# Fused edge convolution, attention and channel mixing on 8 cores: the join of pair sums moves from a DMA to GpSimd, the last strip's second convolution gives one tap a chunk from TensorE to VectorE, and the queues of four engines are reordered

## The chip, the cores and the metric

One Trainium2 chip with 8 NeuronCores runs the same program on each core, every core with 4 of the 32 images and no exchange between cores. The metric is device time in microseconds of the slowest core; the median of the runs counts.

## What is computed

x is (32, 256, 64, 64) in fp32, and so is everything else. Cut to what matters:

```python
edge = relu(bn(dwconv3x3(x, edge_w)))
att = sigmoid(relu(mean(x, (2, 3)) @ fc1_w.T) @ fc2_w.T)
fused = concatenate([x * att[:, :, None, None], edge], axis=1)        # 512 channels
out = bn(einsum('bchw,oc->bohw', fused, fusion_w) + fusion_b)         # "mix"
out = dwconv3x3(out, deform_w)                                        # "y"
out = bn(einsum('bchw,oc->bohw', out, balance_w) + balance_b)
return out * x
```

## The kernel before

Each core walks its 4 images in strips of 16 rows: 16 strips, k from 0 to 15 (LAST). The 256 channels are two chunks (c = 0, 1) of 128 partitions, and a strip of one chunk is 1024 columns. A product of the 1x1 convolutions has four quarters u: output chunk u // 2, half strip u % 2, each 512 columns in one of two PSUM banks (prod).

The stages of a strip, by helper name: **conv** (TensorE, L315, diagonal weights, or begin_acc1 on ScalarE, L555) begins the first 3x3 convolution in the accumulator acc1[c]; **conv1** (VectorE, L832) adds the other taps, the last into edge; **side1_out** (ScalarE, L581) computes one or two taps apart, which GpSimd joins (**join_side1**, L1009) and adds to edge (**add_side1**, L1022); **edge_out** (ScalarE, L566) is bn and relu. **w1** (TensorE, L384 from x, L398 from edge) is the first 1x1 convolution; **mix_out** (ScalarE, L593) takes each quarter out of prod. The second 3x3 convolution: **begin_acc2** (ScalarE, L617) starts the one accumulator acc2, which both chunks use in turn, **conv2** (VectorE, L860) adds three taps, the last into y, and **side_out** (ScalarE, L631) computes five further taps into four term tiles. GpSimd sums them: **sum_a** (L1032) adds tiles 2 and 3 to tiles 0 and 1 by an accumulating DMA; **sum_c** (L1042) adds tile 1 to tile 0, also by DMA; **sum_d** (L1052, tensor_tensor) adds the fifth tap; **finish_y** (L1062, tensor_tensor) adds the terms to y. **w2** (TensorE, L442) is the second 1x1 convolution and **times_x** (VectorE, L876) multiplies by x in place, out of which SyncE stores. **sum_x** (ScalarE, L544) sums x for the attention; at the first strip of an image **squeeze** and **excite** (TensorE), **hide** and **attend** (ScalarE) turn these sums into scales of w1's x half.

Every engine has one queue in program order, written out by hand: a function step(k), for k from 2 to 14, and lists ahead of it and behind it. In step(k) TensorE runs w1 of strip k, w2 of strip k - 2 and conv of strip k + 2, while VectorE runs conv1 of k + 1 and conv2 of k - 1. A helper called for a tap or strip that doesn't exist does nothing. Semaphores carry all dependencies: w2(k, 0) waits for y_ready of both chunks, a product waits until its prod bank is free (mix_out or times_x), side_out of tap 4 waits for sum_a of its chunk.

In strips 0 to 13 five side taps are used, four in strip 14 and two in strip 15, so sum_c runs for strips 0 to 14 and sum_d for 0 to 13. For strip 15 (LAST) the second convolution isn't begun by ScalarE: TensorE runs conv2 (L366) with the first PE2_COUNTS taps of PE2_ORDER in acc1[c], which is free by then, and VectorE adds the rest.

## Time and profile before

| | before |
|---|---|
| median of 3 runs | 437.89 us (437.75 to 438.03) |
| profiled execution, its own time | 437.66 us |
| its span, slowest core (core 1) | 435.9 us |
| spans of the eight cores | 434.9 to 435.9 us |
| TensorE's granted clock | 0.999 to 1.000 on every core |
| TensorE busy | 418.5 us, 96% |
| VectorE busy | 394.1 us, 90% |
| ScalarE busy | 376.1 us, 86% |
| GpSimd busy | 295.3 us, 68% |

The span runs from the first to the last instruction of a core; some 1.8 us of the execution's time lie around it. Busy shares are averages over a head (to about 90 us), twelve like steps and a tail (from about 384 us). In the profile PE is TensorE, DVE VectorE, ACT ScalarE, POOL GpSimd and SP SyncE; times of the rows are us from the span's start. A row of the timeline merges like instructions that follow each other (x4) and gives idle time ahead of them in brackets with what ended it.

### The profile page before, as it was taken

The page shows a single profiled execution, that of the slowest core. Times are in us where ns is not written, and L with a number is a line of the kernel's source. Part 1 is how long each engine was busy: PE and PEld are TensorE (multiplying, and loading weights), DVE is VectorE, ACT ScalarE, POOL GpSimd, SP SyncE. Part 2 cuts the span into 40 slices and gives each one's busy share as a digit, 9 for nine tenths or more (in the row PEclk, how much of TensorE's full clock was granted, in tenths as well). Part 3 has the DMA queues.
Part 4 walks back from the last instruction along what each step waited for, and adds up shares of the span by engine and source line. Part 5 has one row for each costly group of instructions (what it writes and reads, how often), then busy time and mean ns, then how long its engine had stood idle before and what let it go on. Part 6 is the DMA issues. An engine that isn't in the chain of part 4 may idle for free.

```text
span 435.9 us, 3750 instructions; the slowest of 8 cores (434.9 to 435.9 us)
## 1 busy us (share of the span) xinstructions
PE 418.5 (96%) x1036; PEld 184.3 (42%) x1036; DVE 394.1 (90%) x374; ACT 376.1 (86%) x430; POOL 295.3 (68%) x180
## 2 busy tenths in 40 slices
PE   2899999899999999999999999999999999999997
PEld 1344444344444444444444444444444444444442
DVE  4987799999999999999999999999999999955593
ACT  4676999999999999999999999999999889996200
POOL 1005366689669887879669887879669887885450
PEclk9999999999999999999999999999999999999999
DMA  7992474799879999898899999887857977798924
GB/s 180 272 337 85 97 144 96 142 236 213 183 210 200 233 245 245 192 239 208 180 200 210 239 242 247 190 205 144 203 123 166 222 145 194 147 224 179 173 113 177
DMA packets 19637, 83.67 MB, mean 192 GB/s; under 512 B 2448, under 2 KB 2464, under 8 KB 15776
## 3 DMA queue, kind: packets, MB, share of 16 engines
q0 software_dynamic: 8928, 48.24, 56.6%
q1 hardware_dynamic: 10688, 35.20, 23.9%
q8 instruction: 8, 0.13, 0.1%
q14 instruction: 13, 0.11, 0.1%
HBM read 18.42 MB, written 16.78 MB: 81 GB/s over the span
## 4 chain that ended last, share of the span: by engine, by line
PE 43%; ACT 25%; DVE 18%; issue 12%; DMA 2%; ACTq 0%; SPq 0%; DVEq 0%
PE ps_prod L442 13%; DVE ps_acc L832 10%; PE ps_prod L398 10%; PE ps_prod L384 10%; ACT terms L631 9%; PE ps_acc L315 6%; ACT unused L544 4%; ACT term L581 3%; DVE ps_acc L860 3%; PE ps_acc L366 3%; ACT mix L593 3%; ACT edge L566 2%; DVE xring L876 2%; ACT ps_acc L555 2%; ACT ps_acc L617 2%
## 5 line engine op out<-in xcount | busy, mean ns | idle before, releaser
L832 DVE SCALAR_TENSOR_TENSOR ps_acc<-xring,prm,ps_acc 128x1008 f32<-128x1008 f32 (+3 forms) x158 | 189.5, 1253 | 9.7 <-PE ps_acc L315 5.3
L631 ACT ACTIVATE terms<-mix,prm 128x1024 f32<-128x1024 f32 x152 | 165.8, 1139 | 0.0
L384 PE MATMUL ps_prod<-xring,w1x_att 128*128 128x512 f32 x256 | 120.6, 594 | 0.6 <-ACT mix L593 0.5
L398 PE MATMUL ps_prod<-edge,w1e 128*128 128x512 f32 x256 | 120.2, 592 | 0.0
L442 PE MATMUL ps_prod<-y,w_all 128*128 128x512 f32 x256 | 117.7, 595 | 1.1 <-ACT mix L593 1.1
L860 DVE SCALAR_TENSOR_TENSOR ps_acc<-mix,prm,ps_acc 128x1024 f32<-128x1024 f32 x66 | 84.6, 1283 | 11.1 <-ACT ps_acc L617 9.2
L1022 POOL TENSOR_TENSOR edge<-edge,term 128x1008 f32<-128x1008 f32 x30 | 65.5, 2183 | 37.7 <-DVE edge L832 35.5
L1062 POOL TENSOR_TENSOR y<-y,terms 128x1024 f32<-128x1024 f32 x32 | 80.7, 2522 | 11.6 <-DVE y L860 8.4
L1052 POOL TENSOR_TENSOR terms<-terms 128x1024 f32<-128x1024 f32 x28 | 73.1, 2610 | 4.3 <-DMA terms<-terms 3.6
L315 PE MATMUL ps_acc<-xring,diag 128*128 128x504 f32 (+1 forms) x152 | 73.3, 600 | 2.2 <-DVE edge L832 2.1
L384 PEld LDWEIGHTS ps_prod<-xring,w1x_att 128*128 128x128 f32 x256 | 48.2, 190 | 63.1 <-issue 58.3
L442 PEld LDWEIGHTS ps_prod<-y,w_all 128*128 128x128 f32 x256 | 47.8, 190 | 62.6 <-issue 49.5
L398 PEld LDWEIGHTS ps_prod<-edge,w1e 128*128 128x128 f32 x256 | 48.6, 190 | 60.8 <-issue 60.5
L1032 POOL DMA_DIRECT2D terms<-terms x32 | 28.3, 887 | 48.0 <-ACT terms L631 48.0
L593 ACT ACTIVATE mix<-ps_prod,bn 128x512 f32<-128x512 f32 x64 | 49.3, 771 | 11.7 <-PE ps_prod L398 7.2
L876 DVE SCALAR_TENSOR_TENSOR xring<-ps_prod,bn,xring 128x512 f32<-128x512 f32 x64 | 47.7, 747 | 12.5 <-PE ps_prod L442 12.5
L1009 POOL TENSOR_TENSOR term<-term 128x1008 f32<-128x1008 f32 (+1 forms) x15 | 35.3, 2355 | 22.6 <-ACT term L581 22.6
L581 ACT ACTIVATE term<-xring,prm 128x1008 f32<-128x1008 f32 (+1 forms) x45 | 50.6, 1125 | 0.0
L315 PEld LDWEIGHTS ps_acc<-xring,diag 128*128 128x128 f32 x152 | 28.8, 193 | 37.1 <-issue 33.6
L566 ACT ACTIVATE edge<-edge,bn 128x1024 f32<-128x1024 f32 x32 | 39.3, 1232 | 3.1 <-DVE edge L832 2.7
L860 DVE SCALAR_TENSOR_TENSOR y<-mix,prm,ps_acc 128x1024 f32<-128x1024 f32 x32 | 41.0, 1280 | 1.1
L832 DVE SCALAR_TENSOR_TENSOR edge<-xring,prm,ps_acc 128x1024 f32<-128x1024 f32 x32 | 40.8, 1275 | 0.2
(50 smaller groups left out, 166.2 us busy)
## 6 DMA issues: line engine op xcount, KB each, us to landing
terms<-terms POOLq DMA_DIRECT2D x30, 1024.0 KB, 7.2
xring<-in_x SPq DMA_DIRECT2D x32, 512.0 KB, 7.9
terms<-terms POOLq DMA_DIRECT2D x32, 512.0 KB, 6.2
out<-xring SPq DMA_DIRECT2D x30, 512.0 KB, 4.1
w1x_att<-in_w_t SPq DMA_DIRECT2D x4, 256.0 KB, 10.5
out<-xring SPq DMA_DIRECT2D x4, 256.0 KB, 2.4
w1e<-in_w_t SPq DMA_DIRECT2D x1, 256.0 KB, 13.6
w_all<-in_w_t SPq DMA_DIRECT2D x1, 256.0 KB, 15.1
```

The lines of the kernel that those rows point to most:

```text
L315: mm = nc.tensor.matmul(in_rows(acc1[c][:, at:at + rows * WIDTH])[:, :, col:col + cols], diag[:, c, n, :], x_rows(k, c, half * HALF_ROWS + ...
L384: mm = nc.tensor.matmul(prod[:, u % 2, :], w1x_att[:, (k // STRIPS) % 2, cc, (u // 2) * P:(u // 2 + 1) * P], x_half(k, 2 * cc + u % 2), st ...
L398: mm = nc.tensor.matmul(prod[:, u % 2, :], w1e[:, cc, (u // 2) * P:(u // 2 + 1) * P], edge[:, k % 2, cc, half * HALF:(half + 1) * HALF], s ...
L442: mm = nc.tensor.matmul(prod[:, u % 2, :], w2_all[:, cc, o * P:(o + 1) * P], y[:, k % 2, cc, half * HALF:(half + 1) * HALF], start=(cc == ...
L581: nc.scalar.activation(term1_rows(n, c, top), x_rows(k, c, top + dy, ROWS - top, max(0, dx), WIDTH - 1), ACT.Copy, scale=prm[:, at:at + 1] ...
L593: nc.scalar.activation(rows, in_rows(prod[:, u % 2, :]), ACT.Identity, bias=bn[:, 1, 2 + o:3 + o], scale=bn[:, 0, 2 + o:3 + o]).then_inc(m ...
L631: nc.scalar.activation(in_rows(terms[:, c, k % TERM_BUFS, TERM_HOME[n], :]), mix_rows(k, c, tap), ACT.Copy, scale=prm[:, at:at + 1]).then_ ...
L832: nc.vector.scalar_tensor_tensor(out=home, in0=x_rows(k, c, top + dy, rows, col + dx, cols), scalar=prm[:, at:at + 1], in1=acc, op0=ALU.mu ...
L860: nc.vector.scalar_tensor_tensor(out=in_rows(home), in0=mix_rows(k, c, tap), scalar=prm[:, at:at + 1], in1=in_rows(acc2_of(k, c)[:]), op0= ...
L1022: nc.gpsimd.tensor_tensor(strip, strip, term1_rows(0, c), ALU.add).then_inc(side1_added[c], 1)
L1052: nc.gpsimd.tensor_tensor(tiles[:, 0, :], tiles[:, 0, :], tiles[:, 2, :], ALU.add).then_inc(summed[c]["d"], 1)
L1062: nc.gpsimd.tensor_tensor(y[:, k % 2, c, :], y[:, k % 2, c, :], terms[:, c, k % TERM_BUFS, 0, :], ALU.add).then_inc(y_ready[c], 1)
```

## The change

sum_c becomes a tensor_tensor on GpSimd instead of an accumulating DMA, and in GpSimd's step it goes behind the two add_side1. The semaphore of sum_a is split by the parity of the strip (pairs_summed), with waits to match. PE2_COUNTS goes from (4, 4) to (3, 3): TensorE begins strip 15's second convolution with three taps a chunk, and VectorE adds four. The tap counts of the other strips are rewritten with the same values. The queues of TensorE, ScalarE, VectorE and GpSimd are reordered, in the step and in the lists ahead of it and behind it. Many added calls (taps 4 to 7 of conv2, sum_d of strip 14) name taps that don't exist and issue nothing. The diff, cut to its core; left out are the rest of the four lists ahead of the steps.

```diff
 
 
 PE_ORDER = [(0, 0), (0, -1), (1, -1), (1, 1)]
...
-PE_COUNTS = [(0,4), (4,2)] + [(2, 0)] * (TOTAL - 2)
+PE_COUNTS = [(0, 4)] + [(4, 2)] + [(2, 0)] * 14
 SIDE1 = [(0, 1), (-1, 1)]
-SIDE1_COUNTS = [(0, 0)] + [(1, 2)] * (TOTAL - 1)
+SIDE1_COUNTS = [(0, 0)] + [(1, 2)] * 15
 
 
 SIDE_ORDER = [(0, -1), (0, 1), (-1, -1), (-1, 1), (-1, 0)]
-SIDE_COUNTS = [(5, 5)] * (TOTAL - 2) + [(4, 4), (2, 2)]
+SIDE_COUNTS = [(5, 5)] * 14 + [(4, 4)] + [(2, 2)]
...
-PE2_COUNTS = (4, 4)
+PE2_COUNTS = (3, 3)
...
-        summed = [{name: sem(f"summed_{name}{c}") for name in "acd"} for c in range(CHUNKS)]
+        summed = [{name: sem(f"summed_{name}{c}") for name in "cd"} for c in range(CHUNKS)]
+
+        pairs_summed = [[sem(f"pairs_summed{c}_{parity}") for parity in (0, 1)] for c in range(CHUNKS)]
...
         def named_before(k, c, name):
-            step = 1 if name == "d" else 16
-            return step * sum(has_sum(j, c, name) for j in range(k))
+            return sum(has_sum(j, c, name) for j in range(k))
+
+        def pairs_before(k, c):
+            return 16 * sum(has_sum(j, c, "a") for j in range(k % 2, k, 2))
...
@@ -451,13 +455,13 @@
                 w1(k, 3)
                 w2(k - 2, 0)
                 w2(k - 2, 1)
+                w2(k - 2, 2)
                 conv(k + 2, 0, 0, 0)
-                w2(k - 2, 2)
                 conv(k + 2, 0, 1, 0)
+                conv(k + 2, 1, 0, 0)
                 squeeze(k + 1)
-                conv(k + 2, 1, 0, 0)
+                conv(k + 2, 1, 1, 0)
                 w2(k - 2, 3)
-                conv(k + 2, 1, 1, 0)
                 excite(k + 1)
                 conv(k + 2, 0, 0, 1)
...
             conv(2, 0, 0, 0)
             conv(2, 0, 1, 0)
...
             w1(1, 0)
...
             conv(3, 0, 1, 0)
...
             conv(3, 0, 0, 1)
-            w1(1, 3)
             conv(3, 0, 1, 1)
             for k in range(2, LAST):
                 step(k)
...
             w1(LAST, 2)
+            w1(LAST, 3)
             conv2(0, 0, 0)
+            conv2(1, 0, 0)
             conv2(0, 1, 0)
-            w1(LAST, 3)
+            conv2(1, 1, 0)
+            w2(LAST - 2, 0)
+            conv2(1, 0, 1)
+            conv2(1, 1, 1)
+            conv2(1, 0, 2)
+            w2(LAST - 2, 1)
+            conv2(1, 1, 2)
             conv2(0, 0, 1)
-            conv2(1, 0, 0)
+            w2(LAST - 2, 2)
+            conv2(1, 0, 3)
+            w2(LAST - 2, 3)
             conv2(0, 1, 1)
             conv2(0, 0, 2)
-            conv2(1, 1, 0)
-            conv2(1, 0, 1)
             conv2(0, 1, 2)
-            w2(LAST - 2, 0)
-            conv2(0, 0, 3)
-            conv2(0, 1, 3)
-            w2(LAST - 2, 1)
-            w2(LAST - 2, 2)
-            conv2(1, 1, 1)
-            conv2(1, 0, 2)
-            w2(LAST - 2, 3)
-            conv2(1, 1, 2)
-            conv2(1, 0, 3)
-            conv2(1, 1, 3)
             w2(LAST - 1, 0)
             w2(LAST - 1, 1)
             w2(LAST - 1, 2)
+            conv2(0, 0, 3)
+            conv2(0, 1, 3)
             w2(LAST - 1, 3)
             w2(LAST, 0)
             w2(LAST, 1)
             w2(LAST, 2)
+            conv2(1, 1, 3)
             w2(LAST, 3)
 
         @block.scalar
...
                     act.wait_ge(y_ready[c], k - TERM_BUFS + 1)
                 if n == 4:
...
             def step(k):
+                side_out(k - 1, 0, 1)
+                sum_middle(k + 3, 0)
                 side_out(k - 1, 3, 0)
-                sum_middle(k + 3, 0)
                 mix_out(k, 0)
                 begin_acc2(k - 1, 0)
+                side_out(k - 1, 1, 1)
+                sum_middle(k + 3, 1)
+                mix_out(k, 1)
                 side1_out(k + 1, 0, 0)
-                begin_acc1(k + 2, 0)
-                side_out(k - 1, 0, 1)
-                mix_out(k, 1)
-                side_out(k - 1, 1, 1)
                 side_out(k - 1, 2, 1)
                 side_out(k - 1, 3, 1)
-                sum_middle(k + 3, 1)
+                sum_end(k + 4, 0)
                 mix_out(k, 2)
+                begin_acc1(k + 2, 0)
                 side1_out(k + 1, 0, 1)
                 mix_out(k, 3)
-                sum_end(k + 4, 0)
-                side_out(k - 1, 4, 0)
                 side1_out(k + 1, 1, 1)
                 begin_acc2(k - 1, 1)
-                begin_acc1(k + 2, 1)
+                side_out(k - 1, 4, 0)
                 sum_end(k + 4, 1)
                 edge_out(k + 1, 0)
+                begin_acc1(k + 2, 1)
                 hide(k + 1)
                 side_out(k, 0, 0)
                 attend(k + 1)
                 side_out(k, 1, 0)
                 edge_out(k + 1, 1)
+                side_out(k, 2, 0)
                 side_out(k - 1, 4, 1)
-                side_out(k, 2, 0)
...
             more_diagonals()
+            begin_acc1(2, 0)
+            sum_middle(4, 0)
             attend(0)
             mix_out(0, 0)
...
             mix_out(0, 1)
+            edge_out(1, 0)
+            begin_acc1(2, 1)
...
+            edge_out(2, 0)
             for k in range(2, LAST):
                 step(k)
-            side_out(LAST - 1, 3, 0)
             mix_out(LAST, 0)
             side_out(LAST - 1, 0, 1)
+            side_out(LAST - 1, 3, 0)
+            side_out(LAST - 1, 1, 1)
+            side_out(LAST - 1, 2, 1)
+            mix_out(LAST, 1)
             begin_acc2(LAST - 1, 0)
-            side_out(LAST - 1, 1, 1)
-            mix_out(LAST, 1)
-            side_out(LAST - 1, 2, 1)
+            side_out(LAST - 1, 4, 0)
             side_out(LAST - 1, 3, 1)
             mix_out(LAST, 2)
+            side_out(LAST - 1, 4, 1)
             mix_out(LAST, 3)
+            side_out(LAST, 0, 0)
             begin_acc2(LAST - 1, 1)
-            side_out(LAST, 0, 0)
+            side_out(LAST, 1, 0)
+            side_out(LAST, 2, 0)
             side_out(LAST, 0, 1)
             side_out(LAST, 1, 1)
-            side_out(LAST, 1, 0)
+            side_out(LAST, 2, 1)
+            side_out(LAST, 3, 0)
+            side_out(LAST, 3, 1)
+            side_out(LAST, 4, 1)
+            side_out(LAST, 4, 0)
 
...
+                conv1(k + 1, 1, 2, 3)
                 conv1(k + 1, 0, 2, 3)
-                conv1(k + 1, 1, 2, 3)
+                conv1(k + 1, 1, 3, 4)
                 conv1(k + 1, 0, 3, 4)
-                conv1(k + 1, 1, 3, 4)
+                conv2(k - 1, 0, 0, 1)
                 conv1(k + 1, 0, 4, 5)
-                conv2(k - 1, 0, 0, 1)
                 conv1(k + 1, 0, 5, 6)
-                conv1(k + 1, 1, 4, 5)
-                conv1(k + 1, 0, 6, 7)
-                conv1(k + 1, 0, 7, 8)
                 conv2(k - 1, 0, 1, 2)
                 conv2(k - 1, 0, 2, 3)
+                conv1(k + 1, 1, 4, 5)
                 times_x(k - 2, 0)
...
             diagonals()
-            scale_diagonals()
...
             conv1(0, 1, 0, 1)
+            scale_diagonals()
...
             conv2(LAST - 1, 0, 3, 4)
             conv2(LAST - 1, 1, 0, 1)
             times_x(LAST - 2, 0)
-            conv2(LAST, 0, 0, 1)
             conv2(LAST - 1, 1, 1, 2)
+            conv2(LAST - 1, 0, 4, 5)
+            conv2(LAST - 1, 0, 5, 6)
             conv2(LAST - 1, 1, 2, 3)
+            conv2(LAST - 1, 1, 3, 4)
+            conv2(LAST - 1, 1, 4, 5)
+            conv2(LAST - 1, 1, 5, 6)
+            conv2(LAST - 1, 1, 6, 7)
             times_x(LAST - 2, 1)
-            conv2(LAST, 0, 1, 2)
-            conv2(LAST - 1, 1, 3, 4)
-            conv2(LAST, 0, 2, 3)
-            times_x(LAST - 2, 2)
-            times_x(LAST - 2, 3)
+            conv2(LAST - 1, 1, 7, 8)
             conv2(LAST, 1, 0, 1)
             conv2(LAST, 1, 1, 2)
+            times_x(LAST - 2, 2)
+            conv2(LAST, 1, 2, 3)
+            conv2(LAST - 1, 0, 6, 7)
+            conv2(LAST, 1, 3, 4)
+            conv2(LAST - 1, 0, 7, 8)
+            times_x(LAST - 2, 3)
+            conv2(LAST, 1, 4, 5)
+            conv2(LAST, 0, 0, 1)
+            conv2(LAST, 0, 1, 2)
             times_x(LAST - 1, 0)
-            conv2(LAST, 1, 2, 3)
+            conv2(LAST, 0, 2, 3)
+            conv2(LAST, 0, 3, 4)
+            conv2(LAST, 0, 4, 5)
+            conv2(LAST, 0, 5, 6)
             times_x(LAST - 1, 1)
             times_x(LAST - 1, 2)
             times_x(LAST - 1, 3)
+            conv2(LAST, 1, 5, 6)
             times_x(LAST, 0)
             times_x(LAST, 1)
             times_x(LAST, 2)
             times_x(LAST, 3)
+            conv2(LAST, 1, 6, 7)
+            conv2(LAST, 0, 6, 7)
+            conv2(LAST, 1, 7, 8)
+            conv2(LAST, 0, 7, 8)
...
-                               ).then_inc(summed[c]["a"], 16)
+                               ).then_inc(pairs_summed[c][k % 2], 16)
...
-                pool.wait_ge(summed[c]["a"], named_before(k + 1, c, "a"))
+                pool.wait_ge(pairs_summed[c][k % 2], pairs_before(k + 2, c))
                 tiles = terms[:, c, k % TERM_BUFS, :, :]
-                pool.dma_start(out=tiles[:, 0, :], in_=tiles[:, 1, :], accum_op=ALU.add
-                               ).then_inc(summed[c]["c"], 16)
+                nc.gpsimd.tensor_tensor(tiles[:, 0, :], tiles[:, 0, :], tiles[:, 1, :], ALU.add
+                                        ).then_inc(summed[c]["c"], 1)
...
-                for name in "acd":
-                    pool.wait_ge(summed[c][name], named_before(k + 1, c, name))
+                if has_sum(k, c, "a"):
+                    pool.wait_ge(pairs_summed[c][k % 2], pairs_before(k + 2, c))
+                for name in "cd":
+                    if has_sum(k, c, name):
+                        pool.wait_ge(summed[c][name], named_before(k + 1, c, name))
...
                 finish_y(k - 2, 1)
                 sum_a(k - 1, 1)
                 add_side1(k + 1, 0)
-                sum_c(k - 1, 0)
                 join_side1(k + 1, 1)
                 add_side1(k + 1, 1)
+                sum_c(k - 1, 0)
                 sum_c(k - 1, 1)
                 sum_d(k - 1, 0)
                 sum_a(k, 0)
                 finish_y(k - 1, 0)
                 sum_d(k - 1, 1)
...
                 step(k)
+            sum_c(LAST, 0)
+            sum_d(LAST, 0)
+            finish_y(LAST - 2, 1)
             sum_a(LAST - 1, 1)
-            finish_y(LAST - 2, 1)
+            sum_c(LAST, 1)
+            sum_a(LAST, 0)
+            sum_d(LAST, 1)
             sum_c(LAST - 1, 0)
+            sum_d(LAST - 1, 0)
+            finish_y(LAST - 1, 0)
+            sum_a(LAST, 1)
             sum_c(LAST - 1, 1)
-            sum_a(LAST, 0)
-            sum_a(LAST, 1)
-            finish_y(LAST - 1, 0)
             finish_y(LAST - 1, 1)
+            sum_d(LAST - 1, 1)
+            finish_y(LAST, 1)
             finish_y(LAST, 0)
-            finish_y(LAST, 1)
```

## Rows read from the trace of the kernel before

**Rows 1.** The page: busy time by engine, and GpSimd's busy tenths in 40 slices.

```profile
PE 418.5 (96%) x1036; PEld 184.3 (42%) x1036; DVE 394.1 (90%) x374; ACT 376.1 (86%) x430; POOL 295.3 (68%) x180
...
POOL 1005366689669887879669887879669887885450
```

**Rows 2.** Timeline of TensorE, strips 9 to 11: start, length, engine, line, operation.

```profile
258.82 1.88 PE L442 MATMUL ps_prod<-y,w_all 128*128 128x512 f32 x4
...
264.80 1.88 PE L384 MATMUL ps_prod<-xring,w1x_att 128*128 128x512 f32 x4
...
288.81 1.88 PE L384 MATMUL ps_prod<-xring,w1x_att 128*128 128x512 f32 x4
```

**Rows 3.** Timeline of VectorE, the step of strip 9.

```profile
242.92 8.48 DVE L832 SCALAR_TENSOR_TENSOR ps_acc<-xring,prm,ps_acc 128x1024 f32<-128x1024 f32 x7
...
257.39 0.75 DVE L876 SCALAR_TENSOR_TENSOR xring<-ps_prod,bn,xring 128x512 f32<-128x512 f32 x1
```

**Rows 4.** Timeline of ScalarE, the same step.

```profile
259.41 1.12 ACT L555 ACTIVATE ps_acc<-xring,prm 128x1024 f32<-128x1024 f32 x1 [0.73 <-DVE edge L832]
```

**Rows 5.** Groups of instructions by line and shape: count, busy us, mean ns, idle before.

```profile
L1052 POOL TENSOR_TENSOR terms<-terms 128x1024 f32<-128x1024 f32 x28 | 73.1, 2610 | 4.3 <-DMA terms<-terms 3.6 <-ACT terms L631 0.6
```

**Rows 6.** Timeline of GpSimd, the step of strip 10.

```profile
268.39 0.87 POOL L1032 DMA_DIRECT2D terms<-terms  x1 [2.97 <-ACT terms L631]
269.00 2.66 POOL L1062 TENSOR_TENSOR y<-y,terms 128x1024 f32<-128x1024 f32 x1
271.32 2.67 POOL L1052 TENSOR_TENSOR terms<-terms 128x1024 f32<-128x1024 f32 x1
274.21 2.37 POOL L1062 TENSOR_TENSOR y<-y,terms 128x1024 f32<-128x1024 f32 x1 [0.23 <-POOL terms L1052]
276.98 0.90 POOL L1032 DMA_DIRECT2D terms<-terms  x1 [0.39 <-ACT terms L631]
277.95 2.14 POOL L1022 TENSOR_TENSOR edge<-edge,term 128x1008 f32<-128x1008 f32 x1
```

**Rows 7.** Timeline of all engines at the last image change, strips 11 and 12.

```profile
310.18 0.55 PE L332 MATMUL ps_prod<-sums,fc 128*16 128x1 f32 x16 [0.61 <-ACT unused L544]
...
314.90 1.88 PE L384 MATMUL ps_prod<-xring,w1x_att 128*128 128x512 f32 x4
...
316.41 3.21 ACT L631 ACTIVATE terms<-mix,prm 128x1024 f32<-128x1024 f32 x3
...
319.98 0.87 POOL L1032 DMA_DIRECT2D terms<-terms  x1 [5.28 <-ACT terms L631]
...
325.80 2.37 POOL L1062 TENSOR_TENSOR y<-y,terms 128x1024 f32<-128x1024 f32 x1 [0.23 <-POOL terms L1052]
```

**Rows 8.** Timelines of TensorE and then VectorE, the head, to strip 3.

```profile
8.60 1.19 PE L350 MATMUL ps_acc<-y 128*128 128x128 f32 x4 [8.60 <-DVE y L799]
...
82.49 3.70 PE L442 MATMUL ps_prod<-y,w_all 128*128 128x512 f32 x8 [1.12 <-ACT mix L593]
...
92.87 1.45 PE L384 MATMUL ps_prod<-xring,w1x_att 128*128 128x512 f32 x3
...
46.96 6.12 DVE L832 SCALAR_TENSOR_TENSOR ps_acc<-xring,prm,ps_acc 128x1008 f32<-128x1008 f32 x5 [2.16 <-ACT ps_acc L555]
```

**Rows 9.** Timelines of TensorE, VectorE and GpSimd in turn, the tail.

```profile
383.96 1.98 PE L384 MATMUL ps_prod<-xring,w1x_att 128*128 128x512 f32 x4
...
418.41 14.22 PE L442 MATMUL ps_prod<-y,w_all 128*128 128x512 f32 x32
...
391.47 3.94 DVE L860 SCALAR_TENSOR_TENSOR ps_acc<-mix,prm,ps_acc 128x1024 f32<-128x1024 f32 x3 [4.39 <-ACT ps_acc L617]
...
401.54 1.29 DVE L860 SCALAR_TENSOR_TENSOR ps_acc<-mix,prm,ps_acc 128x1024 f32<-128x1024 f32 x1 [4.81 <-ACT ps_acc L617]
...
421.79 1.27 DVE L860 SCALAR_TENSOR_TENSOR y<-mix,prm,ps_acc 128x1024 f32<-128x1024 f32 x1
...
423.23 2.35 POOL L1062 TENSOR_TENSOR y<-y,terms 128x1024 f32<-128x1024 f32 x1 [2.39 <-DVE y L860]
```

More of the change, by code:

```diff
@@ L716, in _ @@
-            begin_acc1(2, 1)
             edge_out(1, 1)
             mix_out(0, 2)
-            edge_out(1, 0)
-            side1_out(2, 1, 1)
             begin_acc2(0, 0)
             mix_out(0, 3)
-            mix_out(1, 0)
             side_out(0, 0, 1)
             side_out(0, 1, 1)
+            side1_out(2, 1, 1)
+            mix_out(1, 0)
             side_out(0, 2, 1)
             side_out(0, 3, 1)
-            sum_middle(4, 0)
-            side_out(0, 4, 0)
             mix_out(1, 1)
```

87 lines of the change are left out of this document (52 added, 35 removed).

## The prediction

> **What bounds the kernel now.** I read the page first: TensorE busy 418.5 us of 435.9, VectorE 394.1, ScalarE 376.1, and GpSimd 295.3, the only engine with room [rows 1]. Shares don't say who decides, so TensorE's timeline came next. Strip 11's first product begins 24.01 us after strip 10's (288.81 - 264.80) [rows 2]. A strip is 28 fp32 matmuls, each in two records, so 56 records at 24.01 / 56 = 0.429 us: the engine never stops there. I call this length the step and give times in it from T, the start of w1(k, 0). VectorE's rows of the same stretch follow each other without idle time, and ScalarE's pause of 0.73 us before begin_acc1 is nearly its only one [rows 3, 4]. So three engines are full at once, TensorE first: only what makes TensorE wait, or takes matmuls from it, moves the time. It waits for others at the head (1.12 us before strip 0's w2 [rows 8]) and at the squeeze of an image change (0.61 us, three of them [rows 7]), and in the tail hardly at all: its last 32 records end at 418.41 + 14.22 = 432.6 [rows 9].
>
> **The taps of the last strip.** PE2_COUNTS 4 to 3 takes one tap of each chunk from TensorE: 2 chunks x 2 halves x 2 records = 8 records of 0.429 us, 3.4 us of the engine that ends the kernel. VectorE gets 2 operations of 1.27 us (the row of the last one [rows 9]). Before, its last y ends at 421.79 + 1.27 = 423.1, the finish_y behind it at 423.23 + 2.35 = 425.6, and w2 of the last strip is due 16 records before 432.6, at 425.8 [rows 9]: 0.2 us to spare. In the old order y would come 2.6 us later against a due time 3.4 us earlier, a stall of 5.8 us that would take back the gain and 2.4 us more. So the new order decides. VectorE idles in the old tail for 4.39 and 4.81 us, both times for begin_acc2 on ScalarE [rows 9]. I walked the new queues from T = 384.0 [rows 9] with the durations above. begin_acc2(14, 0) moves behind mix_out(15, 1) and ends near 394.2; four taps later, at 399.5, begin_acc2(14, 1) can run and ends near 400.8; strip 14's chunk 1 ends at 407.6 and strip 15's chunk 1 at 414.1. Chunk 0 of strip 15 waits for conv2(0, 1, 2), which TensorE ends at 414.9, and has four taps with a times_x between them: y at 420.9. In that queue times_x(14, 1) stands behind the last tap, so w2(14, 3), due at 420.2, begins at 421.6: a stall of 1.4 us. finish_y(15, 0) ends at 423.4, when w2(15, 0) is due anyway. TensorE ends at 430.4 for 432.6: **-2.2 us**. Bounds: -3.4 (no stall) and 0 (another 2.2 us lost in this chain, which has no slack).
>
> **The join on GpSimd.** sum_c leaves the DMA queue and becomes a tensor_tensor, 30 of them (two a strip, none for the last). The nearest row is sum_d's, of the same shape: mean 2610 ns [rows 5]. But two adds begin 2.32 us apart (269.00 and 271.32), though the first record is 2.66 us long; one that needs the add before it begins 2.89 us after it (271.32 and 274.21) [rows 6]. By starts, GpSimd's step is now four adds of 2.32, 0.57 for the dependent one, two add_side1 of 2.1 and a join of about 2.4, and four issues of together 3.1: 19.6 us. Two issues (1.5 us) leave and 2 x 2.32 come: 22.7 us of 24.0. By lengths of records it would be 10.6 for sum_c and sum_d, 5.0 for finish_y, 6.6 for the three others and 1.8 for two issues, 24.0 with no room for any wait, and GpSimd would bound the step. I take the starts, because each begins before the record in front of it ends.
>
> The Trainium skill ("Perfetto Trace Analysis", section GPSIMD Engine Instruction) says that a GpSimd instruction's span in a profile is unreliable and that consecutive starts should be used. By that rule the sum is 22.7 us, without it 24.0, and the overlap of 0.34 us in this trace agrees with the rule.
>
> What hangs on it is when y is due. In an ordinary step the new order of ScalarE puts side_out(k, 3, 0) later by one operation, ending near T + 4.4 of the next step; sum_a(k, 0), which already waited 2.97 us for it, stands in front of the finishing adds in GpSimd's queue [rows 6]. From its start to the end of the second finish_y are 8.2 us (268.39 to 276.58) [rows 6], and 0.4 us lie between the activation and the issue. So y is ready at T + 13.0; w2(k - 2, 0) is due 32 records in, at T + 13.7. 0.7 us to spare: no cost. At an image change ScalarE waits for excite and scales w1x first. There the old sum_a starts at 319.98 and y is finished at 325.80 + 2.37 = 328.17, T + 13.3 with T = 314.90 [rows 7]. One more activation of 1.04 us ahead of it (starts within the group x3 of 3.21 us [rows 7]) makes T + 14.3, which is 0.6 us late, and a stalled product costs about 0.1 on top: **+2.0 us** for strips 4, 8 and 12. Bounds 0 and +4.
>
> The 30 transfers that leave were waited for by GpSimd alone. Its add to chunk 1 of edge ends at T + 20.8 and ScalarE's relu asks for it at T + 22, and the joins now stand behind that add: nothing. The semaphores of sum_a by parity change no count that anyone waits for: nothing. VectorE isn't slowed by a busier GpSimd: seven operations while it adds take 8.48 us, five while it is idle 6.12, both 1.2 us apart [rows 3, 8]. Bound for that: 0 to +2.
>
> **The orders within a step.** TensorE puts w2(k - 2, 2) in front of a conv piece, so it is due two records earlier, at T + 17.2. It needs times_x(k - 2, 0), which ended at 257.39 + 0.75 = 258.14, T + 17.3 (T = 264.80 - 24.01), while the old product began at 258.82 [rows 2, 3]. That is up to 0.35 us once an image, since later steps have moved by it; with mix_out(k, 2), which in steps 3, 7 and 11 comes behind one more sum of x and ends just when w2 is due, **+0.6 us** in all. VectorE has the same operations and as many back-to-back pairs on one accumulator: nothing. ScalarE puts begin_acc1 behind edge_out, and its 0.73 us of waiting goes [rows 4]: nothing by itself, but the sum of x for which squeeze waits comes 1.04 us earlier, more than the 0.61 us that TensorE waits [rows 7]. **-1.6 us** (0.61 twice, some 0.35 at the first change). Late next is the y of the paragraph above.
>
> **The head.** scale_row leaves TensorE's front, where it waited 8.60 us [rows 8], but strip 1's conv waits for VectorE's strip 0 either way: 0 there and +0.5 at its new place. sum_x(4, 0) and two side1_out go to idle time of ScalarE, which is 1.9 us ahead by strip 2; edge_out(2, 0), now last in the list ahead of the steps, costs TensorE 1.0 us, and the 1.12 us before w2(0, 0) go [rows 8]. Walked to strip 3, which began at 92.87 [rows 8]: **-0.7 us**, bounds -2 and +1.5.
>
> **Sum.** -0.7 + 2.0 + 0.6 - 1.6 - 2.2 = -1.9 us. The profiled execution took 437.66 us, 1.8 more than its span and 0.2 under the median of 437.89. So 435.8 there, **436.0** against the median.
>
> **Rivals.** (1) Y isn't late at image changes and the tail gives its whole 3.4 us: -0.7 - 1.6 - 3.4 + 0.3 = -5.4, so 432.5. For it: GpSimd idles 5.28 us before that late sum_a [rows 7]; against it: that time lies before the wait, not behind it. 0.10. (2) The walked gains of the head and the squeeze come to nothing and the tail gives 1 us: 437 to 438.7, no change to speak of. For it: three engines are full, so a wait that goes is soon replaced. 0.22. (3) Slower: GpSimd bounds every step. The way from mix_out(k, 3) over side_out(k, 3, 0), sum_a and three adds to w2 allows a step of 23.3 us; if the adds and the issue cost over 0.7 us more than by their starts, each step grows by the excess, and by their records they would be 1.3 us longer (24.0 for 22.7). Then 0.6 us x 12 steps = 7 us: 443. It decides from 0.7 us on. For it: 295.3 + 30 x 2.6 - 30 x 0.9 = 346 us busy, 79% of the span in a queue that waits in order [rows 1, 5]; against it: the starts. 0.10.
>
> **How the numbers follow.** Forecast, with what lies near it (433.9 to 437.0): 0.58; rivals 0.10, 0.22, 0.10. Repeats of this kernel can't tell under 0.2% from no change, so faster is below 437.0 and slower above 438.8: faster 0.67 (0.58 + 0.10, less a little), same 0.21, slower 0.12 (rival 3 and an edge of rival 2). The range takes in the forecast with its bounds and rival 2, and leaves out rivals 1 and 3, 2 in 10: 433.4 to 438.9.
>
> **What would show it.** Right: L366's group has 24 records; in the tail TensorE waits 1 to 2 us for one times_x before a w2 product and ends some 2 us nearer to strip 15's start; squeeze waits under 0.1 us; w2 at strips 4, 8 and 12 waits half a us or more for GpSimd's y; the new adds begin 2.3 us after each other. Wrong: steps over 24.2 us between image changes with w2 waiting for y (rival 3), strip 3 starting past 93.5, VectorE operations longer than 1.29 us, or w2 of the last strip waiting over 1 us for y.

## The result, and the profile after

| | after | before, same chip |
|---|---|---|
| median | 433.24 us (432.75 to 433.43) | 437.96 us (437.75 to 438.53) |
| ratio | 0.989 (0.9876 to 0.9903) | |
| profiled execution, its span | 433.05 us, 431.2 us | 437.66 us, 435.9 us |
| spans of the eight cores | 430.0 to 431.2 us | 434.9 to 435.9 us |

The kernel became 4.7 us faster; 1.9 us were forecast, and 433.24 lies just under the range. That median counts a fourth execution, of 519.11 us at a lower clock; the other three have 433.05 as theirs, and the ratio uses these three. The page of the changed kernel, the parts that answer to [rows 1, 5]:

```profile
PE 415.0 (96%) x1028; PEld 182.8 (42%) x1028; DVE 396.0 (92%) x376; ACT 375.9 (87%) x430; POOL 338.7 (79%) x180
...
POOL 1023099789969998989969999999969999898950
...
PE 82%; DVE 8%; ACT 5%; issue 2%; DMA 2%; SPq 0%; ACTq 0%; DVEq 0%
...
L1087 POOL TENSOR_TENSOR terms<-terms 128x1024 f32<-128x1024 f32 x30 | 71.2, 2393 | 0.0
L1097 POOL TENSOR_TENSOR terms<-terms 128x1024 f32<-128x1024 f32 x28 | 70.1, 2503 | 0.3
```

TensorE has 8 records less, VectorE 2 operations more, and L1087 is sum_c on GpSimd: 30 operations that wait for nothing. GpSimd is as full as the others between the image changes, and yet 82% of the chain that ended last is TensorE's own work.

TensorE's timeline of the changed kernel: strip 2 and the head, the ordinary step of strip 10, the image change to strip 12, and the tail [rows 2, 7 to 9]:

```profile
69.08 1.98 PE L402 MATMUL ps_prod<-edge,w1e 128*128 128x512 f32 x4 [0.79 <-ACT edge L570]
...
85.08 1.98 PE L446 MATMUL ps_prod<-y,w_all 128*128 128x512 f32 x4 [0.28 <-DVE xring L889]
...
92.02 1.88 PE L388 MATMUL ps_prod<-xring,w1x_att 128*128 128x512 f32 x4
...
263.11 1.88 PE L388 MATMUL ps_prod<-xring,w1x_att 128*128 128x512 f32 x4
...
276.85 5.31 PE L446 MATMUL ps_prod<-y,w_all 128*128 128x512 f32 x12
...
287.12 1.88 PE L388 MATMUL ps_prod<-xring,w1x_att 128*128 128x512 f32 x4
...
307.88 0.55 PE L336 MATMUL ps_prod<-sums,fc 128*16 128x1 f32 x16
...
312.60 1.88 PE L388 MATMUL ps_prod<-xring,w1x_att 128*128 128x512 f32 x4
...
326.33 5.31 PE L446 MATMUL ps_prod<-y,w_all 128*128 128x512 f32 x12
...
381.25 1.98 PE L388 MATMUL ps_prod<-xring,w1x_att 128*128 128x512 f32 x4
...
418.95 9.03 PE L446 MATMUL ps_prod<-y,w_all 128*128 128x512 f32 x20 [1.19 <-DVE xring L889]
```

Read downwards: strip 3 begins at 92.02, not 92.87. The step stays 24.01 us (287.12 - 263.11), and w2 of strip 8 runs its three products in one go. The squeeze at 307.88 has no wait. In strip 12 w2 starts at 326.33, T + 13.7, with no wait for y: the 2 us that I had put there aren't there. In the tail one stall is left, 1.19 us for a times_x. The end comes at 418.95 + 9.03 = 427.98, for 432.63 before.

With T(k) the start of w1(k, 0), TensorE's timelines give each term:

| term of the sum | forecast | measured | from |
|---|---|---|---|
| head, to strip 3 | -0.7 | -0.85 | 92.87 to 92.02 |
| wait before squeeze | -1.6 | -1.45 | steps 3, 7, 11: 25.80, 26.10, 26.09 to 25.57, 25.49, 25.48 |
| y late at strips 4, 8, 12 | +2.0 | 0.0 | these steps still take 24.01 |
| times_x and mix_out in the new order | +0.6 | -0.4 | step 14: 21.04 to 20.64 |
| tail | -2.2 | -1.94 | 48.67 to 46.73 |
| sum | -1.9 | -4.64 | end of TensorE 432.63 to 427.98 |

So 2.0 of the 2.7 us missed are the y that I called late, and 1.0 us is the sign of a small term; the other three terms together gave 0.3 us less than forecast. Strip 0's start differs between profiles whatever the head's order (35.16 before, 35.11 here, 34.31 to 36.06 in the runs below), so the head is better read from strip 0 to strip 3: 57.71 us before, 56.91 here, -0.80.

GpSimd's timeline of the changed kernel, first the joins of strip 9, then the image change, answering to [rows 6, 7]:

```profile
259.80 4.71 POOL L1087 TENSOR_TENSOR terms<-terms 128x1024 f32<-128x1024 f32 x2
264.44 2.40 POOL L1097 TENSOR_TENSOR terms<-terms 128x1024 f32<-128x1024 f32 x1
...
318.72 0.90 POOL L1077 DMA_DIRECT2D terms<-terms  x1 [3.81 <-ACT terms L635]
319.32 2.69 POOL L1110 TENSOR_TENSOR y<-y,terms 128x1024 f32<-128x1024 f32 x1
321.65 2.67 POOL L1097 TENSOR_TENSOR terms<-terms 128x1024 f32<-128x1024 f32 x1
324.56 2.37 POOL L1110 TENSOR_TENSOR y<-y,terms 128x1024 f32<-128x1024 f32 x1 [0.23 <-POOL terms L1097]
```

Chunk 1's finish_y ends at 324.56 + 2.37 = 326.93. With T = 312.60 that is T + 14.3, as walked. The walk was right and the due time wrong. Above it, two joins begin at 259.80 and the add behind them at 264.44: 2.32 us each.

### The profile page after: what moved, and what is told of

Same layout as the page of the kernel before. It is cut to its first block, busy times and chain, and to the rows that moved or that the text cites. A ratio compares the mean times of both kernels' runs of the same rounds, so it can differ in the third digit from the quotient of the medians.

```text
span 431.2 us, 3731 instructions; the slowest of 8 cores (430.0 to 431.2 us)
## 1 busy us (share of the span) xinstructions
PE 415.0 (96%) x1028; PEld 182.8 (42%) x1028; DVE 396.0 (92%) x376; ACT 375.9 (87%) x430; POOL 338.7 (79%) x180
## 4 chain that ended last, share of the span: by engine, by line
PE 82%; DVE 8%; ACT 5%; issue 2%; DMA 2%; SPq 0%; ACTq 0%; DVEq 0%
PE ps_prod L446 24%; PE ps_prod L402 22%; PE ps_prod L388 21%; PE ps_acc L319 12%; DVE ps_acc L845 5%; PE ps_acc L370 2%; ACT terms L635 2%; DVE ps_acc L873 2%; DMA xring<-in_x 2%; ACT term L585 1%; DVE edge L845 1%; DVE y L873 1%; ACT edge L570 1%; ACT mix L597 1%; ACT ps_acc L621 1%
## 5 line engine op out<-in xcount | busy, mean ns | idle before, releaser
L845 DVE SCALAR_TENSOR_TENSOR ps_acc<-xring,prm,ps_acc 128x1008 f32<-128x1008 f32 (+3 forms) x158 | 189.4, 1251 | 8.0 <-PE ps_acc L319 6.2
L446 PE MATMUL ps_prod<-y,w_all 128*128 128x512 f32 x256 | 116.0, 595 | 1.5 <-DVE xring L889 1.5
L873 DVE SCALAR_TENSOR_TENSOR ps_acc<-mix,prm,ps_acc 128x1024 f32<-128x1024 f32 x68 | 87.2, 1282 | 11.1 <-ACT ps_acc L621 10.5
L1067 POOL TENSOR_TENSOR edge<-edge,term 128x1008 f32<-128x1008 f32 x30 | 67.7, 2258 | 18.1 <-DVE edge L845 17.0
L1087 POOL TENSOR_TENSOR terms<-terms 128x1024 f32<-128x1024 f32 x30 | 71.2, 2393 | 0.0
L1097 POOL TENSOR_TENSOR terms<-terms 128x1024 f32<-128x1024 f32 x28 | 70.1, 2503 | 0.3
L1054 POOL TENSOR_TENSOR term<-term 128x1008 f32<-128x1008 f32 (+1 forms) x15 | 36.4, 2425 | 25.0 <-ACT term L585 24.8
```

The source lines that it names most:

```text
L446: mm = nc.tensor.matmul(prod[:, u % 2, :], w2_all[:, cc, o * P:(o + 1) * P], y[:, k % 2, cc, half * HALF:(half + 1) * HALF], start=(cc == ...
L845: nc.vector.scalar_tensor_tensor(out=home, in0=x_rows(k, c, top + dy, rows, col + dx, cols), scalar=prm[:, at:at + 1], in1=acc, op0=ALU.mu ...
L873: nc.vector.scalar_tensor_tensor(out=in_rows(home), in0=mix_rows(k, c, tap), scalar=prm[:, at:at + 1], in1=in_rows(acc2_of(k, c)[:]), op0= ...
L1067: nc.gpsimd.tensor_tensor(strip, strip, term1_rows(0, c), ALU.add).then_inc(side1_added[c], 1)
L1087: nc.gpsimd.tensor_tensor(tiles[:, 0, :], tiles[:, 0, :], tiles[:, 1, :], ALU.add).then_inc(summed[c]["c"], 1)
L1097: nc.gpsimd.tensor_tensor(tiles[:, 0, :], tiles[:, 0, :], tiles[:, 2, :], ALU.add).then_inc(summed[c]["d"], 1)
```

## The experiments

Each time is a median; its ratio to the kernel before, measured together with it, has a 95% interval. "Steps" are differences of T(k), so step 4 runs from strip 4's w1 to strip 5's.

**When is y due?** The code has an answer that I overlooked: w2(k, 0) waits for y_ready[cc] ahead of each chunk's own matmul, and its first matmul reads chunk 0 only. Chunk 1 is due two records (0.86 us) later, at T + 14.6. Theory: y at T + 14.3 is 0.3 us early for its own matmul. Rival: it doesn't matter which matmul waits, and the 2 us are missing for another reason. On the changed kernel:

```diff
-                for cc in range(CHUNKS):
-                    if u == 0:
+                if u == 0:
+                    for cc in range(CHUNKS):
                         pe.wait_ge(y_ready[cc], k + 1)
+                for cc in range(CHUNKS):
```

> The changed kernel, but w2(k, 0) waits for y of both chunks ahead of its first matmul, where it waited for each chunk ahead of that chunk's matmul. Theory A (my +2.0 us for y at image changes failed because only chunk 0's y is due at w2's start, chunk 1's two records or 0.86 us later): with the wait moved, w2 stalls 0.5 to 0.7 us at strips 4, 8 and 12, +1.7 to +2.0 us, 435.1. Rival (the finish of y was simply earlier than my T + 14.3, so the place of the wait doesn't matter): 433.2, no wait for y in the trace.

Measured 435.57 us, ratio 0.9947 (0.9934 to 0.9959), 2.3 us above the changed kernel. TensorE at strip 12, and GpSimd's finish_y:

```profile
328.62 5.39 PE L447 MATMUL ps_prod<-y,w_all 128*128 128x512 f32 x12 [0.59 <-POOL y L1111]
```
```profile
326.11 2.37 POOL L1111 TENSOR_TENSOR y<-y,terms 128x1024 f32<-128x1024 f32 x1 [0.23 <-POOL terms L1098]
```

Steps 4, 8 and 12 take 24.82, 24.81 and 24.83 us, 0.81 each over 24.01, and no other step moves by over 0.05. That is my forecast term (0.6 late, 0.1 on top, three times) to 0.4 us, once the product is made to wait where I had it wait. The theory holds.

**What freed the squeeze?** My reason was ScalarE's order: begin_acc1(k + 2, 1) behind edge_out. That move alone, on the kernel before:

```diff
                 begin_acc2(k - 1, 1)
-                begin_acc1(k + 2, 1)
                 sum_end(k + 4, 1)
                 edge_out(k + 1, 0)
+                begin_acc1(k + 2, 1)
```

> The kernel before with one call moved: ScalarE's begin_acc1(k + 2, 1) goes behind edge_out(k + 1, 0). Theory (ScalarE's wait of 0.73 us and one activation ahead of the sums of x are what squeeze waited for): squeeze waits under 0.1 us, steps 3, 7 and 11 are 0.3, 0.6 and 0.6 us shorter, -1.4 us, 436.5. Rival (that gain needs VectorE's or TensorE's new order): within 0.3 us of before, 438.

Measured 437.59 us, 0.999 (0.9981 to 0.9999): 0.36 us, a quarter of what I expected. Steps 7 and 11 go to 25.85, not 25.49. TensorE at strip 11 of this kernel:

```profile
309.78 0.54 PE L332 MATMUL ps_prod<-sums,fc 128*16 128x1 f32 x16 [0.38 <-DVE xring L876]
```

The wait is now for VectorE: squeeze also needs the prod bank that times_x(k - 2, 2) reads, and that ends at T + 21.0 where squeeze could start at T + 20.8. In the changed kernel it ends at T + 20.6. What makes VectorE earlier? The kernel before has this row in VectorE's timeline of step 12, times_x(10, 2), and one like it in steps 4 and 8:

```profile
334.85 0.75 DVE L876 SCALAR_TENSOR_TENSOR xring<-ps_prod,bn,xring 128x512 f32<-128x512 f32 x1 [0.30 <-PE ps_prod L442]
```

VectorE's timeline of the changed kernel, the same place and then the tail:

```profile
330.96 1.28 DVE L873 SCALAR_TENSOR_TENSOR ps_acc<-mix,prm,ps_acc 128x1024 f32<-128x1024 f32 x1
332.15 0.75 DVE L889 SCALAR_TENSOR_TENSOR xring<-ps_prod,bn,xring 128x512 f32<-128x512 f32 x1
...
391.62 3.94 DVE L873 SCALAR_TENSOR_TENSOR ps_acc<-mix,prm,ps_acc 128x1024 f32<-128x1024 f32 x3 [7.25 <-ACT ps_acc L621]
```

times_x(10, 2) at 332.15 waits no more. The changed TensorE order runs that product ahead of a conv piece. VectorE doesn't idle again until the next image, so it stays 0.4 us ahead for three steps: times_x(k - 2, 2) ends at T + 20.6 for 21.2 when squeeze asks for it, and w2 of step 14, which used to wait for a times_x, goes 0.4 us earlier. To take the two moves apart, TensorE's alone on the kernel before, and then both (e10_w2_first and e11_both_moves, which these texts name, are the same two kernels at a lower clock, told below):

```diff
                 w2(k - 2, 1)
-                conv(k + 2, 0, 0, 0)
                 w2(k - 2, 2)
+                conv(k + 2, 0, 0, 0)
```

> The first of these moves alone, again as e10_w2_first. Theory: steps 7 and 11 stay near 26.0, since VectorE then waits for begin_acc2(k - 1, 1); step 14 is 0.4 us shorter; -0.5 us, 437.5. Rival (w2(k - 2, 2) now waits for times_x(k - 2, 0) in every step): 438.3 or more.

> The kernel before with two moves: w2(k - 2, 2) ahead of conv(k + 2, 0, 0, 0) on TensorE and begin_acc1(k + 2, 1) behind edge_out on ScalarE; the same kernel as e11_both_moves, whose chip granted 0.91 of TensorE's clock throughout. Theory (two waits in a row lie ahead of squeeze, VectorE's for w2(k - 2, 2) and for begin_acc2(k - 1, 1)): squeeze waits under 0.05 us, steps 7 and 11 are 25.5 us for 26.1, step 14 20.6 for 21.0, -1.7 us, 436.3. Rival (the gain belongs to another part of the new order): 437.3 or more.

| kernel | time, us | ratio to before | steps 7, 11 | step 14 |
|---|---|---|---|---|
| before | 438.42 (437.95 beside ScalarE's move) | | 26.10, 26.09 | 21.04 |
| ScalarE's move (the run above) | 437.59 | 0.999 (0.9981 to 0.9999) | 25.85, 25.85 | 21.04 |
| TensorE's move | 437.41 | 0.9973 (0.9962 to 0.9985) | 25.76, 25.76 | 20.64 |
| both | 437.05 | 0.9968 (0.9956 to 0.998) | 25.59, 25.60 | 20.63 |

TensorE at the last squeeze, with TensorE's move alone:

```profile
308.86 0.55 PE L332 MATMUL ps_prod<-sums,fc 128*16 128x1 f32 x16 [0.27 <-ACT unused L544]
```

With both moves:

```profile
309.55 0.54 PE L332 MATMUL ps_prod<-sums,fc 128*16 128x1 f32 x16
```

Each move alone runs into what the other takes away, ScalarE's sum of x here, VectorE's times_x there. TensorE's is the larger: 0.34 of the 0.61 us, where I had expected next to nothing, and all of step 14's 0.4. The two simply add up (0.36 and 1.01 us, 1.37 together), where I had expected 1.7: with both, step 9 takes 24.44 us, since in the old rest of the order times_x(7, 0) ends there at T + 17.45 and w2(7, 2), due at T + 17.2, waits for it. That is the wait that the prediction had priced; in the changed kernel times_x(7, 0) ends at T + 16.9.

**The join: the operation and the order.** sum_c on GpSimd in the old order, on the kernel before:

```diff
-                pool.dma_start(out=tiles[:, 0, :], in_=tiles[:, 1, :], accum_op=ALU.add
-                               ).then_inc(summed[c]["c"], 16)
+                nc.gpsimd.tensor_tensor(tiles[:, 0, :], tiles[:, 0, :], tiles[:, 1, :], ALU.add
+                                        ).then_inc(summed[c]["c"], 1)
```

> The kernel before with sum_c as a tensor_tensor on GpSimd and nothing else, all queues in their old order. Theory (the wait for sum_a's activation hides the two adds of 2.3 us, and no engine that is full depends on the DMA): within 0.5 us of before, 438.0, GpSimd near 340 us busy. Rival 1 (the transfers that leave were what cost the time): 2 us or more faster. Rival 2 (two more adds in front of the join make edge late or fill GpSimd's step): 440 or more, TensorE waiting for edge_out.

Measured 438.08 us, 1.0 (0.9991 to 1.0009): nothing, though GpSimd's busy time rises from 295.3 to 339.0 us. One trace of it is left. In the old order an add of sum_c stands ahead of an add to edge, and ScalarE's edge_out waits for that just before step 5:

```profile
142.05 1.24 ACT L566 ACTIVATE edge<-edge,bn 128x1024 f32<-128x1024 f32 x1 [0.81 <-POOL edge L1022]
```

mix_out(5, 2) then ends at T + 13.7, just when w2 is due, for T + 13.0 before, and w2 starts a little late: steps 5 and 9 take 24.15 and 24.17 us, while steps 7 and 11 are as much shorter. In the changed kernel, where sum_c stands behind both adds to edge, edge_out never waits for GpSimd. And the converse, the changed kernel with sum_c back as a DMA (the same diff backwards):

> The changed kernel with sum_c back as an accumulating DMA in its new place in GpSimd's queue. Theory (the join on GpSimd is worth nothing by itself; by DMA it lands some 6 to 7 us after its issue, the finishing adds come up to 0.8 us later in an ordinary step, and chunk 1's y has more than that to spare): 433.2, within 0.5. Rival 1 (the join on GpSimd is what lets y come in time in the new order): waits for y before w2, 434.5 or more. Rival 2 (GpSimd's fuller queue costs something): 432.5 or less.

Measured 446.37 us, 1.0188 (1.017 to 1.0205): 13 us slower than the changed kernel, most of it in the tail, 56.8 us for 46.7; steps 3, 5, 9 and 10 grow by 0.7 to 1.7 us. GpSimd and TensorE in the tail of this kernel:

```profile
404.01 1.19 POOL L1088 DMA_DIRECT2D terms<-terms  x1
413.05 2.35 POOL L1111 TENSOR_TENSOR y<-y,terms 128x1024 f32<-128x1024 f32 x1 [7.85 <-issue]
415.35 0.89 POOL L1078 DMA_DIRECT2D terms<-terms  x1
415.93 1.21 POOL L1088 DMA_DIRECT2D terms<-terms  x1
423.96 4.64 POOL L1111 TENSOR_TENSOR y<-y,terms 128x1024 f32<-128x1024 f32 x2 [6.83 <-issue]
```
```profile
426.35 15.63 PE L447 MATMUL ps_prod<-y,w_all 128*128 128x512 f32 x30 [9.16 <-POOL y L1111]
```

sum_c(14, 0) is issued at 404.0 and finish_y(14, 0), which needs it, starts at 413.05; sum_c(14, 1) stands behind that finish_y in the queue, and the next one starts 8 us after it. The profile names no releaser here ("issue"), but the transfers that GpSimd issues in this tail take 5.9 to 8.9 us to land. As an add each step takes 2.3 us. So the new tail order rests on the join, and neither has a price of its own. Of the 13 us some 2.6 are a lower clock behind the 9.16 us wait: its 30 records take 15.63 us, where 30 x 0.429 are 12.9 (last section). I had priced the transfers that leave at nothing.

**How near is GpSimd to being the bound?** One more 1024-column add a strip on the changed kernel's GpSimd, into a tile that nobody reads afterwards:

```diff
+                if c == 1:
+                    nc.gpsimd.tensor_tensor(tiles[:, 1, :], tiles[:, 1, :], tiles[:, 1, :], ALU.add
+                                            ).then_inc(extra, 1)
```

> The changed kernel with one more add of 1024 columns a strip on GpSimd (tile 1 of the terms to itself behind sum_c of chunk 1, which nobody reads; the output stays the reference's). It asks how near GpSimd is to the bound. Theory (by starts GpSimd has 22.7 us of work in a step of 24.0, and 8 us idle in an image; one more add is 2.3 a step, 9.3 an image): steps without an image change become near 25 us, w2 waits for y, +4 to +9 us, 437 to 442. Rival (its idle time is real room): within 0.5 us, 433.3.

Measured 436.55 us, 0.9972 (0.9961 to 0.9983), 3.3 us above the changed kernel and just under the 437 to 442 of the theory. Steps 5, 6, 9, 10 and 13 take 24.3 to 24.5 us, steps 7, 11 and 14 grow by 0.3 to 0.4, and steps 4, 8 and 12 don't grow. The waits of TensorE's weight loads in this kernel (waited for: us in total, times, longest):

```profile
PEld ps_prod L447 <- POOL y L1116: 10.6, 13, 1.1
```

2.3 us more a step, 9.3 an image, make 1.1 us of stall an image (0.28, 0.48 and 0.33 in steps 9 to 11). So some 8 us an image were free, about what the starts leave (an image takes 3 x 24.0 + 25.5 = 97.5; less 4 x 22.7 that is 6.7). By the lengths of the records the step was full at 24.0, and only GpSimd's idle time at the image change (3.81 us in the row at 318.72) could have taken in any of the 9.3 us. So the starts count. Rival 3 falls by the steps themselves, which stay at 24.01 us.

The Trainium skill ("Perfetto Trace Analysis", section GPSIMD Engine Instruction) says to time GpSimd by consecutive starts; this run agrees with it.

**The taps.** Only PE2_COUNTS = (3, 3), with the fourth tap right behind the third in VectorE's old queue, on the kernel before:

```diff
-PE2_COUNTS = (4, 4)
+PE2_COUNTS = (3, 3)
...
+            conv2(LAST, 0, 3, 4)
...
+            conv2(LAST, 1, 3, 4)
```

> The kernel before with PE2_COUNTS (3, 3) and VectorE's fourth tap of each chunk right behind its third, order otherwise old. Theory (the last y had 0.2 us to spare): 2.6 us more on VectorE against a due time 3.4 us earlier, a stall of 5.8 us before the last w2, +2.4 us in all, 440.3. Rival (VectorE's idle time in the tail takes the two taps): up to -3.4 us, 434.6.

Measured 439.61 us, 1.0037 (1.0024 to 1.0051): slower. TensorE's tail of this kernel:

```profile
418.10 6.85 PE L442 MATMUL ps_prod<-y,w_all 128*128 128x512 f32 x12 [2.72 <-DVE xring L876]
425.54 8.85 PE L442 MATMUL ps_prod<-y,w_all 128*128 128x512 f32 x20 [0.59 <-DVE xring L876]
```

The tail takes 50.5 for 48.67 us. The 3.4 us of matmuls are gone. In their place stand two waits of 3.3 us together, for a times_x behind the added taps and not for y as I had it, and 1.5 us of a lower clock behind the first one: its 12 records take 6.85 us, those of strip 12 in the changed kernel 5.31. That the sum (+1.8 for +2.4) is near is luck.

**Blocks of the change**, each on the kernel before: join and tail (lists, parities, three taps), join and head (all four lists ahead of the steps), and both with the two moves above but the rest of the step in the old order. (e7_dma_join is the changed kernel with sum_c back as a DMA, above.)

> The kernel before with the join on GpSimd and the new lists behind the steps with three taps a chunk; e7_dma_join's wait of 9 us for y(14) says that this tail needs the join. Theory: tail 46.8 us for 48.7, a stall of 1.2 us before w2(14, 3) and none for y(14), -1.9 us, 436.1. Rival (the tail also needs the steps' new order, which ends ScalarE's and GpSimd's work otherwise): a stall at w2(14, 0) or at w2(13, 0), 437 or more.

> The kernel before with the join on GpSimd and the new lists ahead of the steps. Theory: strip 3 starts at 92.0 for 92.9, with 0.8 us of waiting for edge_out(2, 0) and 0.4 for times_x in place of four waits for mix_out; nothing is given back: -0.8 us, 437.1. Rival (later steps of the old order give it back): within 0.2 us of before.

> The kernel before with four parts of the change and no more: the join on GpSimd, the new lists ahead of the steps, the new lists behind them with three taps a chunk, and the two moves within the step; all else in the step is old. If the parts account for the change: strip 3 at 92.0, steps 7 and 11 25.5 us, step 14 20.6, tail 46.7, 433.2 to 433.6. If the rest of the step's new order matters (side_out and the sums of x on ScalarE, sum_c behind the joins on GpSimd): 434.5 or more.

| on the kernel before | time, us | before | ratio | what moves |
|---|---|---|---|---|
| join + tail | 436.39 | 438.42 | 0.9955 (0.9941 to 0.9968) | tail 48.67 to 46.73 |
| join + head | 437.50 | 438.46 | 0.9979 (0.997 to 0.9988) | strip 0 to 3 56.38 for 57.71; step 3 gives 0.6 back |
| all, rest of step old | 434.48 | 438.42 | 0.991 (0.9897 to 0.9924) | tail 46.75, strip 0 to 3 56.91, steps 7 and 11 25.60, step 14 20.64 |

Tail -2.0, head -1.0 and moves -1.4 add up to 4.4; together they are 3.9 of the 4.7. The remaining 0.8 is in the rest of the step's order: without it steps 5 and 9 are 0.2 us longer and steps 7 and 11 0.1. y isn't what w2 waits for there: in step 5 (T = 142.58) GpSimd has ended it at T + 12.1. ScalarE's edge_out waits for the add to edge, as with the join alone,

```profile
141.72 1.24 ACT L569 ACTIVATE edge<-edge,bn 128x1024 f32<-128x1024 f32 x1 [1.07 <-POOL edge L1066]
```

and so mix_out(5, 2) ends at T + 13.80 (T + 12.6 in the changed kernel), and w2 starts at T + 13.85 for T + 13.73. So sum_c's place behind the adds to edge is worth something once sum_c is an add; no run moves it alone.

**The same at a lower clock.** The tail's lists without the join, the head's lists alone, and first looks at the two step moves were measured where every core had a mean granted clock of 0.90 to 0.92, in the kernel before too (475.04 us).

> The kernel before with the changed lists behind the steps on all four engines and PE2_COUNTS (3, 3); head, step and the DMA for sum_c are old (sum_a's semaphore is split by parity, as these lists need it). Theory (the tail is worth what its own walk says, wherever the steps end): from w1(15, 0) to the last product 46.7 us for 48.7, with one stall of 1.2 us before w2(14, 3), -1.9 us, 436.0. Rival (the tail needs the sums on GpSimd to have y(14) in time): a second stall before w2(14, 0), 437 or more.

> The kernel before with the changed lists ahead of the steps on all four engines, sum_c still by DMA. Theory: strip 3 starts at 92.0 for 92.9, with a wait for edge_out(2, 0) of some 0.8 us in place of three waits for mix_out, and nothing is given back later: -0.8 us, 437.1. Rival (later steps take it back): within 0.2 us of before.

The tail without the join took 482.10 us, 1.0133 (1.0101 to 1.0165): slower, and for the reason above, as w2(14, 0) waits 7.89 us for y. The head alone took 476.88, 1.0018 (0.9982 to 1.0054), TensorE's move 474.69, 0.9984 (0.9968 to 1.0001), both moves 474.5, 0.9981 (0.9957 to 1.0005). These three can't be told from nothing, so the moves' worth rests on their runs at full clock (above), and the head's on its run with the join.

**A better tail.** VectorE idles 7.25 us in the changed tail (the row at 391.62), waiting for begin_acc2(14, 0), which ScalarE does behind four side_out. Moved up, with times_x spread evenly and the w2 of strip 13 later on TensorE, every tap fits in by my walk. On the changed kernel, cut to its core:

```diff
             mix_out(LAST, 0)
+            begin_acc2(LAST - 1, 0)
...
-            begin_acc2(LAST - 1, 0)
...
-            w2(LAST - 2, 2)
-            conv2(1, 0, 3)
-            w2(LAST - 2, 3)
...
             conv2(0, 1, 2)
+            w2(LAST - 2, 2)
+            w2(LAST - 2, 3)
```

> The changed kernel with a tail of another order: begin_acc2(14, 0) right behind mix_out(15, 0) and begin_acc2(14, 1) right behind mix_out(15, 2) on ScalarE; TensorE's conv2 pieces ahead of w2(13, 1) and w2(13, 2); VectorE's taps follow, with times_x where its product is due. Theory (VectorE's 7.3 us of waiting for begin_acc2(14, 0) is what makes times_x(14, 1) late for w2(14, 3)): that stall of 1.2 us and the small ones behind it go, TensorE runs from w1(15, 0) to the end in 45 us for 46.7, -1.6 us, 431.6. Rival (the last y on GpSimd is the next thing late): half of it, 432.6.

Measured 437.58 us, 0.9991 (0.9982 to 1.0): 4.3 us worse than the changed kernel. VectorE and TensorE in this tail:

```profile
412.41 1.28 DVE L870 SCALAR_TENSOR_TENSOR y<-mix,prm,ps_acc 128x1024 f32<-128x1024 f32 x1 [4.19 <-PE ps_prod L446]
```
```profile
415.60 16.95 PE L446 MATMUL ps_prod<-y,w_all 128*128 128x512 f32 x32 [3.29 <-DVE xring L886]
```

The last tap writes y, and y(15) uses y(13)'s buffer: it waits until w2(13, 3), which I had moved behind it, has read that. I had walked every wait but this one. With y(15) in a buffer that is free by then (edge of strip 14, read for the last time by w1(14)), on top of the same lists:

```diff
+        def y_of(k, c):
+            return edge[:, 0, c, :] if k == LAST else y[:, k % 2, c, :]
...
-                    if exists(k - 2):
+                    if k == LAST:
+                        dve.wait_ge(w1_done, 4 * LAST)
+                    elif exists(k - 2):
```

> The changed kernel with e9_tail_new's tail order, and y of strip 15 in the half of edge that strip 14 has left, where e9 had it in the buffer of y(13) and so waited 4.2 us for w2(13, 3). Theory (that buffer was e9's only mistake): conv2(15, 1, 3) runs near 408.3, no stall over 0.3 us in the tail, 45 us from w1(15, 0) to the last product for 46.7, -1.6 us against the changed kernel, 431.6. Rival (the last y on GpSimd is the next thing late): 432.6.

Measured **431.88 us**, 0.9853 (0.984 to 0.9866): faster than both kernels, the changed one by 0.0037 of the time, 1.6 us. TensorE's tail of this kernel:

```profile
409.21 10.46 PE L449 MATMUL ps_prod<-y,w_all 128*128 128x512 f32 x24
419.51 7.03 PE L449 MATMUL ps_prod<-edge,w_all 128*128 128x512 f32 x16
```

No stall is left, and the tail takes 44.9 us: with 8 records less than before's 48.67 that is 3.4 us of matmuls and 0.3 of waits. (e9_tail_new, which the text above names, is the same tail with the old buffer.)

## Why the prediction missed, point by point

- **What bounds the kernel**: right. The change is found whole in TensorE's waits and matmuls.
- **"y is ready at T + 14.3, which is 0.6 us late"**: wrong, +2.0 for 0.0, and most of the miss. The step that failed is the due time. I took T + 13.7, the start of w2(k - 2, 0), as due for both chunks; chunk 1 is read two records later. 0.3 us are left, shown by the run that waits for both chunks first (+2.3 us). Rival 1 (0.10) had y in time too, for another reason (GpSimd's idle time ahead of sum_a), and with a whole 3.4 us from the tail, which didn't come; that its 432.5 is nearer to the result than my 436.0 is in part luck.
- **times_x and mix_out in the new order**: wrong sign, +0.6 for -0.4. I asked what TensorE would wait for when it comes earlier, and not what VectorE no longer waits for: the early w2(k - 2, 2) ends VectorE's 0.30 us wait, and the lead returns in step 14. The 0.35 us of VectorE's lateness that I had used was a product of that wait. With the two moves alone such a wait does come, once (0.43 us in step 9); the rest of the new order takes it away.
- **Squeeze**: the size right (-1.6 for -1.45), the reason half right, so the size is in part luck. ScalarE's move alone gives 0.25 of 0.61 us; the second wait, for times_x in the shared prod bank, was not in my account, and TensorE's move ends it.
- **Taps and tail**: mechanism right, -2.2 for -1.94. The stall stands before w2(14, 3) and for that times_x, at 1.19 us for 1.4. The walk held to 0.2 us all along: VectorE's first tap of strip 14 at 391.62 is 10.4 us after T(15), where it had 10.2.
- **The join**: costs nothing, as forecast, and GpSimd isn't the bound (rival 3): steps stay at 24.01 us. That the 30 transfers leave counts for nothing was right in the old order only (1.0); in the new one they would cost 13 us.
- **A busier GpSimd doesn't slow VectorE**: right, means of 1251 and 1282 ns after 1253 and 1283. The Trainium skill ("SBUF — State Buffer", section SBUF: two separate sides) has VectorE and GpSimd exclude each other where VectorE has two SBUF inputs and the GpSimd operation reads SBUF; the taps read one of theirs from PSUM, and their unchanged means agree.
- **Head**: right, -0.7 for -0.85 (-0.80 from strip 0), with the 0.79 us wait for edge_out(2, 0) that I had put at 1.0.

## What to carry to other kernels

An operand is due when the matmul that reads it starts, not when its product does; with three engines full, two records decided over 2 us. When a product moves earlier, ask who waited for it: 0.3 us given back to a full engine once an image shows up wherever that engine is waited for later. And an order is priced together with the operation and the buffers it rests on: the join is worth nothing in the old order and 13 us in the new, the better tail is a loss of 4 us until one buffer moves.

## What the runs showed of the chip

After waits of 2.7 to 9.2 us TensorE didn't come back at full speed. Windows of the kernel with the new tail and the old buffer (busy us and records of PE, PEld, DVE, ACT, POOL; granted clock; DMA share; GB/s):

```profile
405.00:411.00 6.00, 6.00 (x16) 2.65 (x15) 3.19 (x4) 0.00 (x0) 4.70 (x2) 1.00 0.91 218
411.00:416.00 5.00, 1.71 (x5) 0.64 (x4) 3.59 (x4) 0.00 (x0) 2.17 (x1) 0.87 0.00 0
416.00:422.00 6.00, 6.00 (x8) 2.31 (x8) 4.53 (x5) 0.00 (x0) 0.68 (x2) 0.54 0.22 87
```

In 6 us TensorE does 16 records before the 3.29 us wait and 8 after it, at a granted clock of 0.54: mostly the lower level, 1.2 GHz for 2.4. The stall thus cost about 3 us on top of itself: the 32 records behind it take 16.95 us, where 32 x 0.429 are 13.7. The kernel with the DMA joins shows the same behind its 9.16 us wait, with 15 records in the 8.65 us that TensorE is busy, at 0.68, and the kernel with the taps alone behind its 2.72 us, with 12 in 6.85 us at 0.78:

```profile
425.00:435.00 10.00, 8.65 (x15) 3.76 (x16) 4.72 (x5) 0.00 (x0) 5.95 (x3) 0.68 0.13 52
...
418.00:425.00 7.00, 6.85 (x12) 2.80 (x12) 6.60 (x8) 0.00 (x0) 1.91 (x2) 0.78 0.19 75
```

The changed kernel's 1.19 us wait brought no such drop: its clock stays 1.00 to the end.

```profile
418.90:428.00 9.10, 9.03 (x20) 3.63 (x20) 3.66 (x5) 0.00 (x0) 1.83 (x1) 1.00 0.48 176
```

The prediction costed its stalls at full speed, which was right for the changed kernel and not for the tap move in the old order.
